# One-hot table lookup: ids brought to every partition by DMA into SBUF instead of by matmuls into PSUM

### What is the reference?

```python
# ids: (2048, 26) int32; tables of 1000 to 125000 rows of 128; eight tables have 1000 rows
e = jnp.stack([tbl_0[ids[:, 0]], ..., tbl_25[ids[:, 25]]], axis=1)
combined = jnp.concatenate([e, r_dense_x[:, None, :]], axis=1)        # 27 features
interact = jnp.einsum('bfd,bgd->bfg', combined, combined)
z = interact[:, _TRIU_I, _TRIU_J]                                     # 351 pairs
h = jnp.concatenate([z, r_dense_x], axis=1)
h = jnp.maximum(h @ W_top1 + b_top1, 0.0)                             # 479 x 512
h = jnp.maximum(h @ W_top2 + b_top2, 0.0)                             # 512 x 256
y = h @ W_top3
```

### What does the change do?

Each block of 256 samples has its eight rows of ids copied by DMA from DRAM to all 125 partitions of `ids_wide` (two buffers, 8 x 256 int32 each, 112 and 13 partitions in two transfers). Blocks 0 and 1 are loaded from the sync queue, block 0 ahead of the tables and block 1 behind the fourth table; each later one is issued by ScalarE after the last read of the block two before it. VectorE and ScalarE compare from this tile. The selecting matrix, its matmuls, the conversion of the ids to float16 and their semaphores go; the freed PSUM gives the lookups two output tiles of their own. The SBUF that is set aside for the descriptors of GpSimd's indirect DMAs is set to 4096 bytes per partition.

```diff
@@ -32,6 +32,7 @@
 RAW_BUFS = 3
+WIDE = CROWS // 16 * 16
 ACT_CHUNKS = [3, 7]
@@ -184,13 +185,11 @@
         one_hot = sb("one_hot", [CROWS, OH_BUFS, BLOCK], F32R)
-        small = sb("small", [33, BATCH // 2])
-        ids16 = small[0:NO, :].bitcast(F16)
-        y = small[32:33, 0:BLOCK]
+        ids_wide = sb("ids_wide", [CROWS, 2, NO, BLOCK], I32)
+        y = sb("y", [1, BLOCK])
         one = sb("one", [P, 1])
         distance = sb("distance", [CROWS, BLOCK])
-        pick = sb("pick", [NO, NO, CROWS], F16)
         row_no_i = sb("row_no_i", [P, CHUNKS], I32)
@@ -198,11 +197,9 @@
             "p (r n) -> p r n", r=RAW_BUFS)
-        ids_int = ct[0:NO, 1].rearrange("p g s f -> p (g s f)")[:, 0:BATCH].bitcast(I32)
         ring = [ps(f"ring{r}", [P, 2, 512]) for r in range(2)]
-        spread_ids = ps("spread_ids", [P, 2, BLOCK])
-        table_out = ps("table_out", [P, 2, BLOCK])
+        table_out = [ps(f"table_out{r}", [P, 2, BLOCK]) for r in range(2)]
         mlp = [ps(f"mlp{r}", [P, 2, BLOCK]) for r in range(2)]
@@ -211,8 +208,7 @@
         gathered = [[sem(f"gathered{r}_{u}") for u in range(NT)] for r in range(ROW_BUFS)]
-        ids_loaded = sem("ids_loaded")
-        ids_converted = sem("ids_converted")
+        ids_loaded = [sem(f"ids_loaded{r}") for r in range(2)]
         raw_loaded = [sem(f"raw_loaded{r}") for r in range(RAW_BUFS)]
@@ -221,8 +217,6 @@
         weights_loaded = sem("weights_loaded")
-        ids_spread = sem("ids_spread")
-        ids_spread_act = sem("ids_spread_act")
         one_hot_made = sem("one_hot_made")
@@ -272,14 +266,17 @@
-        def ids_bank(q):
-
-
-            return ring[1][:, 0, :].rearrange("p (r n) -> p r n", r=2) if q in (2, 3) else spread_ids[:]
+        def load_ids(eng, block):
+
+
+            start = ids_rows[0, block * BLOCK:block * BLOCK + 1].offset
+            for a, b in ((0, WIDE), (WIDE, CROWS)):
+                src = bass.AP(ids_rows.tensor, start, [[0, b - a], [BATCH, NO], [1, BLOCK]])
+                eng.dma_start(ids_wide[a:b, block % 2], src).then_inc(ids_loaded[block % 2], 16)
-            return (mlp[0] if q < NO and q % 2 else table_out)[:, 0, :]
+            return table_out[q % 2][:, 0, :]
@@ -325,7 +322,7 @@
             sp.dma_start(idx[:, 0, :], ids[:, 0, :]).then_inc(idx_loaded[0], 16)
-            sp.dma_start(ids_int, ids_rows).then_inc(ids_loaded, 16)
+            load_ids(sp, 0)
             for k, f in enumerate(ONE_HOT):
@@ -333,6 +330,7 @@
                 if k == RAW_BUFS:
+                    load_ids(sp, 1)
                     for r in range(DENSE_BUFS):
@@ -355,13 +353,10 @@
             pool.memset(ident[:], 0.0).then_inc(cleared, 1)
-            pool.memset(pick[:], 0.0).then_inc(cleared, 1)
             pool.iota(row_no_i[:], [[1, CHUNKS]], base=0, channel_multiplier=CHUNKS).then_inc(consts_made, 1)
-            pool.wait_ge(cleared, 2)
+            pool.wait_ge(cleared, 1)
             pool.affine_select(out=ident[:], in_=ident[:], compare_op=ALU.not_equal, fill=1.0, base=0,
                                pattern=[[-1, P]], channel_multiplier=1).then_inc(consts_made, 1)
-            pool.affine_select(out=pick[:], in_=pick[:], compare_op=ALU.not_equal, fill=1.0, base=0,
-                               pattern=[[-1, NO], [0, CROWS]], channel_multiplier=1).then_inc(consts_made, 1)
             for t in range(TILES):
@@ -377,49 +372,20 @@
         def _(pe):
-            def spread_pair(bank, p):
-
-                for q in (2 * p, 2 * p + 1):
-                    at = q // NO * BLOCK
-                    mm = pe.matmul(bank[0:CROWS, q % 2, :], pick[:, q % NO, :], ids16[:, at:at + BLOCK],
-                                   start=True, stop=True)
-                return mm
-
-            def spread(p):
-
-                if p >= 2:
-                    pe.wait_ge(one_hot_made, dve_made_count(1 if p == 2 else 2 * p - 1, CHUNKS - 1))
-                if p < LOOKUPS // 2:
-                    spread_pair(ids_bank(2 * p), p).then_inc(ids_spread, 1)
-
-            def spread_act(p):
-
-                if p:
-                    pe.wait_ge(one_hot_made_act, act_made_count(2 * p - 1, CHUNKS - 1))
-                spread_pair(mlp[1], p).then_inc(ids_spread_act, 1)
-
             def look_up(q):
                 k = q % NO
-                if q >= NO and q % 2:
-                    spread((q + 1) // 2)
                 for c in range(CHUNKS):
                         pe.wait_ge(one_hot_made, dve_made_count(q, c))
-                    if q < NO and q % 2 and c == CHUNKS - 2 and q > 3:
-                        spread((q + 1) // 2)
                     if c == 0 and q >= 2:
-                        pe.wait_ge(table_read, q - 1 if q < NO else q)
+                        pe.wait_ge(table_read, q - 1)
                     hot = one_hot[:, (q * CHUNKS + c) % OH_BUFS, :]
                               stop=(c == CHUNKS - 1)).then_inc(one_hot_used, 1)
-                if q == 1:
-                    spread(2)
-                if q < NO - 1 and q % 2:
-                    spread_act((q + 1) // 2)
@@ -487,16 +453,10 @@
-            pe.wait_ge(consts_made, 3)
-            pe.wait_ge(ids_converted, 1)
-            spread(0)
-            spread_act(0)
-            spread(1)
+            pe.wait_ge(consts_made, 2)
             for q in range(HEAD_LOOKUPS):
                     pe.wait_ge(lo_made, q + 1)
-                if q == 3:
-                    pe.wait_ge(ids_converted, 2)
                 look_up(q)
@@ -531,14 +491,16 @@
                 act.copy(looked_up[:, q // NO % 2, q % NO, :], table_bank(q)).then_inc(table_read, 1)
+                if q % NO == NO - 1 and q + 1 < LOOKUPS - NO:
+                    load_ids(act, q // NO + 2)
                 n = act_made_count(q, c) - 1
-                act.wait_ge(ids_spread_act, q // 2 + 1)
+                act.wait_ge(ids_loaded[0], 32)
                 if n:
                     act.wait_ge(one_hot_made_act, n)
-                act.activation(distance[:], mlp[1][0:CROWS, q % 2, :], ACT.Abs,
+                act.activation(distance[:], ids_wide[:, 0, q, :], ACT.Abs,
                                bias=minus_row[0:CROWS, c:c + 1]).then_inc(distance_made, 1)
@@ -598,8 +560,6 @@
-            act.wait_ge(ids_loaded, 16)
-            act.copy(ids16[:, 0:BLOCK], ids_int[:, 0:BLOCK]).then_inc(ids_converted, 1)
             split_high(0)
@@ -613,8 +573,6 @@
                     place_table(0, k - 1)
-                if k == 1:
-                    act.copy(ids16[:, BLOCK:BATCH], ids_int[:, BLOCK:BATCH]).then_inc(ids_converted, 1)
                 if k == 3:
@@ -662,11 +620,12 @@
                     return
+                block = q // NO
                 if c == 0:
-                    dve.wait_ge(ids_spread, q // 2 + 1)
+                    dve.wait_ge(ids_loaded[block % 2], 32 * (block // 2 + 1))
                 if q * CHUNKS + c >= OH_BUFS:
                     dve.wait_ge(one_hot_used, q * CHUNKS + c - OH_BUFS + 1)
-                dve.tensor_scalar(one_hot[:, (q * CHUNKS + c) % OH_BUFS, :], ids_bank(q)[0:CROWS, q % 2, :],
+                dve.tensor_scalar(one_hot[:, (q * CHUNKS + c) % OH_BUFS, :], ids_wide[:, block % 2, q % NO, :],
                                   row_no[0:CROWS, c:c + 1], None, ALU.is_equal).then_inc(one_hot_made, 1)
@@ -691,7 +650,7 @@
-            dve.wait_ge(consts_made, 3)
+            dve.wait_ge(consts_made, 2)
             dve.tensor_copy(row_no[:], row_no_i[:]).then_inc(row_no_made, 1)
@@ -704,7 +663,6 @@
                 if k == 6:
-                    dve.wait_ge(ids_converted, 2)
                     dve.memset(ct[:, :, :, :, NF:FPAD], 0.0).then_inc(padding_made, 1)
@@ -724,7 +682,7 @@
-    nc = bacc.Bacc("TRN2", target_bir_lowering=False, num_devices=1)
+    nc = bacc.Bacc("TRN2", target_bir_lowering=False, num_devices=1, dynamic_dma_scratch_size=4096)
     ids = np.asarray(inputs["ids"])
               ["W_top2"] + [f"tbl_{f}" for f in range(TABLES)]}
```

### What does the profiler show before the change?

How to read it: one execution, slowest core, us unless ns; L and a number is a source line. 1 busy time by engine, 2 the same in 40 slices (tenths; PEclk the granted TensorE clock), 3 DMA queues, 4 the chain that set the end, 5 groups by cost and what they waited for, 6 DMA issues and landing times.

```text
span 443.8 us, 7621 instructions
## 1 busy us (share of the span) xinstructions
PE 403.8 (91%) x2876; PEld 369.7 (83%) x2876; DVE 308.5 (70%) x651; ACT 216.1 (49%) x475; POOL 277.7 (63%) x297
## 2 busy tenths in 40 slices
PE   1587889989999999999999999999999999969958
PEld 1476689889898899989898899989998999859847
DVE  0676899999777887698867887688778876301400
ACT  2487636365455363536363544537263636434432
POOL 7777777777777777777777777777777770000000
PEclk9998699999999999999999999999999999979997
DMA  4548322234123522252224322252224320210220
GB/s 123 179 162 222 108 55 53 55 88 118 50 52 80 138 55 55 65 125 80 52 64 105 102 55 53 71 148 53 52 64 118 89 54 7 56 42 10 40 50 0
DMA packets 42410, 34.95 MB, mean 79 GB/s; under 512 B 31454, under 2 KB 36279, under 8 KB 42366
## 3 DMA queue, kind: packets, MB, share of 16 engines
q0 software_dynamic: 9216, 18.89, 16.6%
q1 hardware_dynamic: 32438, 14.92, 12.9%
q10 hardware_dynamic: 720, 0.66, 0.5%
HBM read 28.68 MB, written 5.76 MB: 78 GB/s over the span
## 4 chain that ended last, share of the span: by engine, by line
PE 74%; DMA 10%; DVE 9%; SPq 2%; ACT 2%; issue 2%; ACTq 0%
PE ring L453 23%; PE table_out L416 13%; PE table_out L417 11%; PE mlp L469 10%; DMA z<-in_tbl 7%; PE mlp L477 5%; PE ring L438 4%; DVE one_hot L669 4%; PE mlp L471 3%; PE spread_ids L384 2%; DVE z L688 2%; DVE z L687 2%; DMA z_dram<-z 2%; PE mlp L481 1%; DVE ct L692 1%
## 5 line engine op out<-in xcount | busy, mean ns | idle before, releaser
L373 POOL DMA_INDIRECT rows<-in_tbl,idx x288 | 275.0, 955 | 87.6 <-issue 85.8
L669 DVE TENSOR_SCALAR one_hot<-spread_ids,row_no 125x256 fp32r<-125x256 f32 x484 | 194.9, 475 | 2.0 <-issue 0.6
L416 PE MATMUL table_out<-one_hot,tab_hi 125*128 125x256 f32 x480 | 129.2, 305 | 12.2 <-DVE one_hot L669 6.5
L453 PEld LDWEIGHTS ring<-ct 128*128 128x128 f32 x1024 | 123.5, 194 | 5.5 <-issue 3.4
L453 PE MATMUL ring<-ct 128*128 128x108 f32 x1024 | 125.4, 277 | 0.0
L417 PE MATMUL table_out<-one_hot,tab_lo 125*128 125x256 f32 x480 | 121.9, 287 | 0.0
L416 PEld LDWEIGHTS table_out<-one_hot,tab_hi 125*128 125x128 f32 x480 | 93.2, 194 | 20.0 <-DVE tab_lo L680 6.8
L417 PEld LDWEIGHTS table_out<-one_hot,tab_lo 125*128 125x128 f32 x480 | 94.2, 196 | 0.0
L687 DVE COPY z<-ring 27x216 f32<-27x216 f32 x64 | 34.2, 534 | 85.1 <-PE ring L453 84.8
L556 ACT COPY z<-ring 27x216 f32<-27x216 f32 x64 | 34.6, 541 | 62.0 <-PE ring L453 62.0
L469 PE MATMUL mlp<-pairs,w_sb 117*128 117x256 f32 (+1 forms) x216 | 51.6, 379 | 9.2 <-DMA pairs<-z_dram 9.2
(11 more groups left out here) (40 smaller groups left out, 197.8 us busy)
## 6 DMA issues: line engine op xcount, KB each, us to landing
z_dram<-z SPq DMA_DIRECT2D x28, 175.5 KB
rows<-in_tbl,idx POOLq DMA_INDIRECT x288, 2.6
z<-in_tbl SPq DMA_DIRECT2D x8, 500.0 KB
pairs<-z_dram SPq DMA_DIRECT2D x14, 117.0 KB
pairs<-z_dram SPq DMA_DIRECT2D x7, 104.0 KB
w_sb<-in_W_top SPq DMA_DIRECT2D x1, 702.0 KB
z_dram<-z SPq DMA_DIRECT2D x8, 87.8 KB
dense_t<-in_dense_cols ACTq DMA_DIRECT2D x5, 128.0 KB, 2.5
```

What stands on the lines that cost most here:

```text
L373: pool.indirect_dma_start(rows[:, t % ROW_BUFS, i, :], None, tables[f], bass.IndirectOffsetOnAxis(ap=idx[:, t, f:f + 1], axis=0)).then_inc ...
L416: pe.matmul(table_bank(q), tab_hi[0:CROWS, k, c, :], hot, start=(c == 0), stop=False)
L453: mm = pe.matmul(ring[n % 2][:, i // 4, (i % 4) * cols:(i % 4 + 1) * cols], left, ct[:, t % 2, g, :, 0:NF], start=True, stop=True)
L669: dve.tensor_scalar(one_hot[:, (q * CHUNKS + c) % OH_BUFS, :], ids_bank(q)[0:CROWS, q % 2, :], row_no[0:CROWS, c:c + 1], None, ALU.is_equa ...
```

### How long did it take before?

| | |
|---|---|
| time, median of 3 (lowest to highest) | 444.14 us (443.7 to 445.79) |
| the profiled execution | 445.59 us, span 443.8 us |
| TensorE matmul / weight load busy | 403.8 us (91%) / 369.7 us (83%) |
| VectorE / ScalarE / GpSimd busy | 308.5 us (70%) / 216.1 us (49%) / 277.7 us (63%) |
| share of the chain of waits | TensorE 74%, DMA 10%, VectorE 9% |
| mean granted TensorE clock | 0.973 |

### What was predicted before the run?

VectorE was taken to bind as much as TensorE from 55 to 110 us, after the tables' arrival, and TensorE alone to 375 us. Savings of 17 us less 7 us of head gave 10 us less: 434 us, range 424 to 450.

### Did it help?

The kernel now needs 11.2% more time.

The changed kernel took 494.51 us (median of 4, 491.2 to 496.19) against 444.81 us before; the ratio is 1.112 (95% interval 1.1064 to 1.1177), 49.7 us slower. The profiled execution has a span of 491.6 us.

The account below looks back on a forecast made before the run.

Parts of the forecast that it names:

- Savings of 17 us from TensorE's stream and quicker compares: About 10 us behind 110 us without spreading matmuls; before that, 2 to 3 us and about 5 us, with quicker compares.
- 0.55 us predicted: One spreading pair in TensorE's chain: 0.36 us, plus the next matmul taking 0.31 instead of 0.12 us.
- some 19 were counted: Spreading matmul pairs behind 110 us, where TensorE bounds: some 19, saving about 10 us.
- the predicted 0.20 to 0.33 us: VectorE's time for each compare read from SBUF, against 0.40 us before.
- A head longer by 7 us: At the kernel's start, the first two blocks of ids delay the tables, taken as 7 us.
- The bounds of "under 4" to 10 us for one block: First block in the head: 10 us at the tables' pace, under 4 at 288 GB/s.
- The second block, taken to fit partly beside idle DMA engines: In the head, the second load partly uses idle DMA engines; with the first block, 7 us in all.
- The way to the other side: Compares from SBUF delay 288 GpSimd gathers by 0.3 us each, giving near 500 us; slower overall had chance 0.25.

### Why was the prediction wrong?

The prediction was 434 us, 10 us faster than before; the kernel was 49.7 us slower.

**The main cause.** The loads that bring the ids to all partitions are slow, and five of the six later ones run into the transfers that feed the perceptron. Without the six later loads the kernel took 446.1 us in place of 494.5 us, and with them moved by half a block of 256 samples, as slow as before, 447.1 us. It takes both, slowness and moment: with the loads quick (4.5 to 6.3 us) and issued at the same moment, TensorE waited 8.7 to 9.3 us for its pairs of tiles and the kernel took 437.2 to 437.9 us (three layouts, one run each), about 8 us less than before the change and near the 434 us predicted. As built, each load is 1.02 MB, and the two that were timed in each of the kernels with slow loads took 13.2 to 14.3 us. ScalarE issued five of them 3 to 5 us ahead of the store of a pair of tiles to DRAM. The four stores' issue then took 16.6 in place of 4.6 us in the first such pair, the reload began 20.4 in place of 7.8 us after the first store, and TensorE waited for the pairs, 41.2 us in all against 8.7 us without the later loads (32.5 us). The same matmuls were busy 16.2 us longer, with the mean granted clock at 0.924 against 0.965. The Trainium skill, DMA: Bandwidth & Descriptors, section "Issuing engines are not separate DMA queues", says that transfers issued by different engines end on the same 16 DMA engines and interleave there. The trace agrees: the stores came from the sync queue and the loads from ScalarE's, and the stores went back to 5.05 us as soon as the last load was done.

**Step by step:**

- *Savings of 17 us from TensorE's stream and quicker compares.* Right in mechanism, 3 us low. With no loads of ids at all (all ids zero) the kernel took 425.6 us, 19.9 us less than the 445.5 us of before on that chip. A pair of tiles took 2.1 us less, 0.53 us for each pair of spreading matmuls taken out (0.55 us predicted). The trace of before has 21 such pairs behind 110 us, where some 19 were counted. Eight compares took 2.50 us, 0.31 us each, inside the predicted 0.20 to 0.33 us.
- *A head longer by 7 us.* Mis-sized: 20.5 us (446.1 without the later loads, 425.6 without any). The first load put the first table back by 14.3 us, and the fourth and fifth tables lay 12.0 in place of 5.4 us apart. The bounds of "under 4" to 10 us for one block took the rate of other transfers, up to 288 GB/s. This transfer ran at 1.02 MB / 13.5 us = 76 GB/s. The second block, taken to fit partly beside idle DMA engines, did not.
- *The six later loads.* This is the step that failed: the sum has no term for them. The DMA engines were about 30% busy on average in the kernel before, which looks like room. An average hides when a transfer has to be done. In the kernel before, the first reload was issued at 102.6 us and TensorE began on its pairs at 111.2 us, so a reload that is 12.6 us late makes TensorE wait, and the loads were issued at just that time. The missing term is 494.5 - 446.1 = 48.4 us.
- *The way to the other side.* The prediction named gathers held up by compares from SBUF, with a time near 500 us. The time came near that by chance, as the mechanism did not occur: the 288 gathers took 965 ns on average against 955 ns, and GpSimd waited 35.5 us for TensorE.

In one line: 445.5 - 19.9 + 20.5 + 48.4 = 494.5 us. Each term is the difference between two of these kernels' times, so the line adds up by construction and is no further proof.

**Why the loads were slow** is narrowed, not settled. With the same bytes the timed loads took 4.5 to 6.3 us when each partition read its own copy of the ids, when the one copy was laid out so that a partition read one run of 8 KB, and when each partition started 64 bytes further on; those kernels took 437.5, 437.9 and 437.2 us. So it is neither the bytes, nor the 1 KB pieces by themselves, nor a zero step over partitions by itself, nor one source for all by itself. What is left is their combination: 125 partitions reading the same eight 1 KB pieces that lie 8 KB apart. The cause behind that stays open.

### What carries over to other kernels?

A transfer that is spread over idle time on average can still stand in the way: before adding one, look in the queues' timeline for the short transfers that an engine waits for, and issue the new one where none is near (here half a block of samples away, worth 47 us). A broadcast from DRAM to all partitions is a large transfer with a rate of its own, so measure that rate before pricing it, and keep the rows that one partition needs next to each other in DRAM (here 4.5 to 5.9 in place of 13.5 to 14.3 us). When a change that takes work from the bounding engine gets slower, take out its new transfers first: with all of them out this kernel took 425.6 us, which showed that the arithmetic had been a gain.

### What did the runs show of the hardware that was not expected?

- 125 partitions reading the same eight 1 KB pieces, 8 KB apart in DRAM, got 76 GB/s (1.02 MB / 13.5 us); with one run of 8 KB for each partition, from the same single copy, 1.02 MB / 4.5 us = 227 GB/s.
- Such a slow load beside a store filled the DMA engines without moving much: 9 tenths busy from 113.8 to 122.5 us at 48 to 84 GB/s, against 7 to 8 tenths at 159 to 205 GB/s for the store before the change.
- VectorE's compares ran in some 2.50 us for eight while GpSimd was issuing gathers, and in 2.19 us while it was not. In the kernel after, GpSimd waited for TensorE from 210.87 to 213.18 us, and its last gather began at 397.97 us; a line of GpSimd's timeline, then VectorE's:

```profile
213.18 0.95 POOL L368 DMA_INDIRECT rows<-in_tbl,idx  x1 [2.30 <-PE ring L404]
```
```profile
205.53 2.48 DVE L628 TENSOR_SCALAR one_hot<-ids_wide,row_no 125x256 fp32r<-125x256 int32 x8
...
210.95 2.19 DVE L628 TENSOR_SCALAR one_hot<-ids_wide,row_no 125x256 fp32r<-125x256 int32 x8
...
393.29 2.51 DVE L628 TENSOR_SCALAR one_hot<-ids_wide,row_no 125x256 fp32r<-125x256 int32 x8
...
398.15 2.19 DVE L628 TENSOR_SCALAR one_hot<-ids_wide,row_no 125x256 fp32r<-125x256 int32 x8
```

All eight groups of eight compares behind 66 us that met no gather took 2.16 to 2.19 us, and the 42 that ran mostly beside gathers took 2.30 to 2.65 us. So it was VectorE that was the slower one, by some 0.04 us a compare, and not the gathers. No experiment took GpSimd's work away, so the cause is not shown.
